# Moving the MLP stages of a recommendation tower to later quarters of a software pipeline

### What does this kernel compute?

```python
e = stack([tbl_f[ids[:, f]] for f in range(26)], axis=1)          # gathers
x = layer_norm(dense_t @ Wd.T, gd, bd)                            # 256 -> 128
y = layer_norm(einsum('bnd,ed->bne', e, Ws), gs, bs)              # 64 -> 128
y = layer_norm(einsum('bne,pn->bep', y, Wsi), gsi, bsi)           # 26 -> 32
T = concatenate([x[:, None, :], swapaxes(y, 1, 2)], axis=1)       # 33 vectors
Z = einsum('bnd,bmd->bnm', T, T)                                  # gram
out = layer_norm(Z[:, tril] @ Wl.T, gl, bl) * mask                # 528 -> 512, 384 kept
h = maximum(concatenate([out, dense_t], 1) @ W_top1 + b_top1, 0)  # 640 rows of W_top1 count
h = maximum(h @ W_top2 + b_top2, 0)                               # 512 -> 256
y = h @ W_top3                                                    # 256 -> 1
```

### Which lines change?

Layer 1 moves from quarters 15 and 16 to 18 and 19, layer 2 from 18 to 20, layer 3 from 19 to 21 and the store from 20 to 22. On TensorE, layer 2 now stands ahead of the pair transposes, and the transposes back (`interact_back`) stand between the projection and the second half of layer 1, no longer at the start of the quarter. Layer 2 writes the first half of `b_l1`, layer 3 writes `b_l0`. The first relu pair, the scale of the interaction and the copy of its transposes move to the end of ScalarE's quarter. The waits that guard the two banks change with that.

```diff
-LAYER1 = 15
-LAYER2 = 18
-LAYER3 = 19
-STORE = 20
+LAYER1 = 18
+LAYER2 = 20
+LAYER3 = 21
+STORE = 22
 # TensorE
             def pair_rows(t):
-                after(pe, h1_relued, 4 * (t - 1) + 2)
+                after(pe, zz_copied, t)
             def interact(t):
                 pe.wait_ge(zt_copied, 2 * (t + 1))
-                after(pe, h1_relued, 4 * t)
                 after(pe, h2_relued, 2 * (t - 1))
             def interact_back(t):
                 pe.wait_ge(z_ready, t + 1)
+                after(pe, h1_relued, 4 * (t - 1) + 2)
+                after(pe, y_copied, t - 1)
             def layer1(t, k):
                 pe.wait_ge(zz_copied, t + 1)
-                if k == 1:
+                if k == 0:
+                    pe.wait_ge(zt_copied, 2 * min(t + 2, T))
                     after(pe, y_copied, t)
+                else:
+                    pe.wait_ge(z_ready, min(t + 2, T))
             def layer2(t):
-
                 pe.wait_ge(h1_relued, 4 * (t + 1))
-                pe.wait_ge(z_ready, min(t + 2, T))
-                        last = nc.tensor.matmul(b_l1[:, (m + 2) * P:(m + 3) * P], ...
+                        last = nc.tensor.matmul(b_l1[:, m * P:(m + 1) * P], ...
             def layer3(t):
                 pe.wait_ge(h2_relued, 2 * (t + 1))
+                pe.wait_ge(zt_copied, 2 * min(t + 3, T))
+                pe.wait_ge(zz_copied, min(t + 2, T))
-                    last = nc.tensor.matmul(b_l1[:, 0:P], ...
+                    last = nc.tensor.matmul(b_l0[:, 0:P], ...
 # TensorE's loop over h
-                if (t := tile(h, INTERACT_BACK)) is not None:
-                    interact_back(t)
                 if ab:
                     transposes(*ab)
...
                     project(*bc)
+                if (t := tile(h, LAYER2)) is not None:
+                    layer2(t)
                 if (t := tile(h, PAIRS)) is not None:
                     pair_rows(t)
...
                     layer1(t, 0)
+                if (t := tile(h, INTERACT_BACK)) is not None:
+                    interact_back(t)
                 if (t := tile(h, LAYER1 + 1)) is not None:
                     layer1(t, 1)
-                if (t := tile(h, LAYER2)) is not None:
-                    layer2(t)
 # ScalarE's loop over h
                     copy_embt(*ab)
-                if (t := tile(h, LAYER1 + 1)) is not None:
-                    relu1(t, 0)
...
                     copy_mixed(*bc)
-                if (t := tile(h, INTERACT_NORM)) is not None:
-                    scale_o(t)
                 if (last := part(h, PROJECT + 2)):
                     copy_zs(*last)
-                if (t := tile(h, INTERACT_BACK)) is not None:
-                    copy_z(t)
...
                     copy_y(t)
+                if (t := tile(h, LAYER1)) is not None:
+                    relu1(t, 0)
+                if (t := tile(h, INTERACT_NORM)) is not None:
+                    scale_o(t)
+                if (t := tile(h, INTERACT_BACK)) is not None:
+                    copy_z(t)
                 if (t := tile(h, LAYER1 + 1)) is not None:
                     relu1(t, 1)
                 if (t := tile(h, DENSE_NORM)) is not None:
                     scale_x(t)
```

More of the change, by code:

```diff
@@ L419, in layer2 @@
                 pe.wait_ge(h1_relued, 4 * (t + 1))
-                pe.wait_ge(z_ready, min(t + 2, T))
                 for m in range(2):
                     for c in range(4):
-                        last = nc.tensor.matmul(b_l1[:, (m + 2) * P:(m + 3) * P], w2[:, c, m * P:(m + 1) * P], h1[:, c, :],
+                        last = nc.tensor.matmul(b_l1[:, m * P:(m + 1) * P], w2[:, c, m * P:(m + 1) * P], h1[:, c, :],
                                                 start=(c == 0), stop=(c == 3))
@@ L428, in layer3 @@
                 pe.wait_ge(h2_relued, 2 * (t + 1))
+                pe.wait_ge(zt_copied, 2 * min(t + 3, T))
+                pe.wait_ge(zz_copied, min(t + 2, T))
                 for c in range(2):
-                    last = nc.tensor.matmul(b_l1[:, 0:P], w3p[:, c, :], h2[:, c, :], start=(c == 0), stop=(c == 1))
+                    last = nc.tensor.matmul(b_l0[:, 0:P], w3p[:, c, :], h2[:, c, :], start=(c == 0), stop=(c == 1))
                 last.then_inc(y_done, 1)
@@ L587, in relu2 @@
                 for m in range(2):
-                    nc.scalar.activation(h2[:, m, :], b_l1[:, (m + 2) * P:(m + 3) * P], ACT.Relu, bias=b2[:, m:m + 1]).then_inc(h2_relued, 1)
+                    nc.scalar.activation(h2[:, m, :], b_l1[:, m * P:(m + 1) * P], ACT.Relu, bias=b2[:, m:m + 1]).then_inc(h2_relued, 1)
             def copy_y(t):
                 act.wait_ge(y_done, t + 1)
-                nc.scalar.activation(y_sb[:, t, :], b_l1[0:1, 0:P], ACT.Copy).then_inc(y_copied, 1)
+                nc.scalar.activation(y_sb[:, t, :], b_l0[0:1, 0:P], ACT.Copy).then_inc(y_copied, 1)
             for h in range(QUARTERS):
```

### Where does the old version spend its time?

One profiled execution on the slowest core, in us unless ns is written; L12 is line 12 of the kernel. 1 busy time (PEld: TensorE's weight loads), 2 busy tenths in 40 slices (PEclk: granted clock), 3 DMA queues, 4 the chain that ended last, 5 costly groups with the idle time before them and its releaser, 6 DMA issues.

```text
span 621.9 us, 17561 instructions
## 1 busy us (share of the span) xinstructions
PE 522.8 (84%) x6955; PEld 390.4 (63%) x6955; DVE 518.9 (83%) x1073; ACT 295.7 (48%) x730; POOL 403.4 (65%) x422
## 2 busy tenths in 40 slices
PE   1462777689999999999999999999899899988886
PEld 1352555547676767676767676676767577756566
DVE  3499689999999999999998989898989789996610
ACT  0410243545555546464645465555546364635422
POOL 6777775777777777777777777777777777400000
PEclk9955877899999999999999999999999899998999
DMA  7311111111111111111111121111111111100000
GB/s 181 104 25 33 27 29 30 27 35 27 35 29 35 28 37 28 36 27 27 38 27 36 27 38 28 35 29 37 27 38 28 27 27 27 20 1 2 1 1 2
DMA packets 22609, 20.22 MB, mean 33 GB/s; under 512 B 12016, under 2 KB 14720, under 8 KB 22528
## 3 DMA queue, kind: packets, MB, share of 16 engines
q0 software_dynamic: 13312, 13.66, 12.3%
q1 hardware_dynamic: 8400, 4.33, 2.7%
q10 hardware_dynamic: 816, 1.11, 0.6%
HBM read 19.07 MB, written 0.01 MB: 31 GB/s over the span
## 4 chain that ended last, share of the span: by engine, by line
PE 41%; DVE 21%; issue 15%; POOL 9%; ACT 8%; DMA 4%; SPq 2%; ACTq 0%; DVEq 0%; POOLq 0%
POOL emb L255 9%; PE b_y L342 7%; PE b_l L397 7%; PE b_l L414 6%; PE b_l L423 5%; PE b_z L354 4%; DVE nrm L774 3%; DVE V L807 3%; DMA emb<-in_tbl,idx 3%; PE b_mix L330 3%; ACT mixed L501 3%; PE b_a L312 2%; DVE yb L789 2%; DVE byn L784 2%; PE b_a L321 2%
## 5 line engine op out<-in xcount | busy, mean ns | idle before, releaser
L255 POOL DMA_INDIRECT emb<-in_tbl,idx x416 | 402.7, 968 | 132.8 <-issue 117.6
L506 ACT ACTIVATE sq<-yb 128x1024 f32<-128x1024 f32 x64 | 67.7, 1057 | 154.8 <-DVE yb L789 154.8
L789 DVE TENSOR_TENSOR yb<-b_y,bias_y 128x1024 f32<-128x1024 f32 x64 | 78.1, 1220 | 20.3 <-PE b_y L342 19.8
L342 PE MATMUL b_y<-mixed,projw 64*128 64x512 f32 x256 | 74.0, 655 | 24.2 <-ACT mixed L501 24.1
L807 DVE TENSOR_TENSOR V<-yb,rstd_y 128x256 f32<-128x256 f32 x256 | 91.9, 422 | 2.2
L796 DVE TENSOR_REDUCE var_y<-sq 128x32 f32<-128x1024 f32 x64 | 77.8, 1216 | 7.0 <-ACT sq L506 5.6
L397 PE MATMUL b_l<-wlt,zt 128*128 128x512 f32 x160 | 72.9, 602 | 0.8 <-issue 0.8
L330 PE MATMUL b_mix<-mix,byn 128*128 128x128 f32 x512 | 72.3, 287 | 0.0
L321 PE MATMUL b_a<-gram_w,embt 128*128 128x128 f32 x416 | 64.7, 298 | 6.0 <-ACT embt L490 5.2
L490 ACT ACTIVATE embt<-b_a 128x512 f32<-128x512 f32 (+1 forms) x64 | 33.0, 516 | 76.6 <-PE b_a L312 76.5
L354 PEld LDWEIGHTS b_z<-V 128*32 128x32 f32 x4096 | 46.0, 111 | 34.5 <-issue 17.8
(11 more groups left out here) (131 smaller groups left out, 686.8 us busy)
## 6 DMA issues: line engine op xcount, KB each, us to landing
emb<-in_tbl,idx POOLq DMA_INDIRECT x416, 2.5
dense<-in_r_dense_t SPq DMA_DIRECT2D x16, 128.0 KB, 2.2
V<-in_L_rec_Wl ACTq DMA_DIRECT2D x1, 1056.0 KB, 5.2
w<-in_W_top SPq DMA_DIRECT2D x2, 512.0 KB, 6.4
w<-in_W_top SPq DMA_DIRECT2D x1, 768.0 KB, 5.3
out_y<-y_sb SPq DMA_DIRECT2D x16, 0.5 KB
idx<-in_ids SPq DMA_DIRECT2D x1, 195.0 KB, 5.1
wd<-in_L_rec_Wd SPq DMA_DIRECT2D x1, 128.0 KB
```

Of the source, the lines that this page charges most:

```text
L255: pool.indirect_dma_start(out=emb[t % 2][:, f, :], out_offset=None, in_=tables[f], in_offset=bass.IndirectOffsetOnAxis(ap=idx[:, t, f:f + ...
L342: last = nc.tensor.matmul(b_y[:, j2, :], projw[r, :], mixed[c % 2][r, :], start=True, stop=True, tile_position=(64 * j2, 0))
L789: nc.vector.tensor_tensor(yb[c % 2][:, :, :, :].rearrange("e h s p -> e (h s) p"), b_y[:, :, :].rearrange("e h (s p) -> e (h s) p", p=NP), ...
```

### What were the times without the change?

| what | us |
|---|---|
| median of three runs | 621.76 (621.75 to 624.07) |
| the profiled execution's own time | 624.07 |
| its span | 621.9 |
| TensorE (PE) busy | 522.8 (84%) |
| VectorE (DVE) busy | 518.9 (83%) |
| GpSimd (POOL) busy | 403.4 (65%) |
| ScalarE (ACT) busy | 295.7 (48%) |

### Did it help?

Slower: a run takes 0.82% more time than it did.

The changed kernel takes 627.4 us, median of four runs (625.97 to 629.1), against 621.75 us for the kernel before beside it: a ratio of 1.0082, 95% interval 1.0052 to 1.0112. The profiled execution has a span of 626.9 us (before: 621.9) and nearly the same mean granted clock, 0.946 (0.948).

The account below looks back on a forecast made before the run. The prediction took GpSimd's gathers to pace the kernel and the drain to decide the change: 4.5 - 1 + 2 - 1 = +4.5 us on 621.8 us, so 626.3 us, between 620.5 and 631.

Parts of the forecast that it names:

- No change in the steady part: Between 120 and 540 us: a new order on TensorE and ScalarE gives GpSimd nothing; no change, at most 1 or 2 us.
- GpSimd as the sole pace: Between 120 and 540 us: GpSimd paces the kernel with 328 gathers, 1.28 us each, about 33 us a tile.
- slack of some 2 us a tile: Steady part: the small new stalls, such as the scale of x behind the relus, fall into this slack.
- Up to the last gram the moved work balances: Drain, up to the last gram: the moved pieces balance, so the sum has no term for them.
- About 1 us less ahead of the last interaction: Layer 1 of tile 14 gives way to half of layer 1 and layer 2 of tile 13: about 1 us less at best.
- Behind the last interaction: Layer 1 of tile 14 adds 4.5 us, overlapping the norm about 1 us; serial relu, scale, transpose and copy add some 2 us.
- The layers of tile 15 themselves: End of the drain: these layers stay serial, 4.48 and 2.06 us.
- The range and the chances: Whole kernel: 620.5 to 631 us; faster by over 0.5% 0.15, within 0.5% 0.25, slower by over 0.5% 0.60.
- The strongest way to be not slower: Steady part: fewer waits in the projection chain and on GpSimd give back 5 us, leaving 621.5 us; no chance of its own.

### Why was the prediction right, and which of its terms were off?

**The main cause.** The change made the kernel 0.8% slower (627.4 us against 621.75), and the loss is made in the drain. The drain is what is left when the last gram, the last product of the 33 vectors, is done. The MLP of each tile was put two to three quarters later, so half of layer 1 and all of layer 2 of tile 13, which used to run ahead of the last gram, now run behind it, and more of the chain there is serial. From the last gram to the last layer 3 it took 27.33 us before and 33.76 us after: 4.45 us more work of TensorE (21.80 to 26.25 us) and 2.0 us more of its idle time. The last gram itself came 1.5 us earlier, which leaves the 5.0 us between the two profiles. With the change made for the last five of 16 tiles alone, that way was 33.75 us and the kernel 0.97% slower (0.63 to 1.32%): the full loss, with eleven tiles left as they were.

**No change in the steady part: right.** The prediction held that the gathers on GpSimd pace the kernel there, 328 in 420 us, 1.28 us each, so that a new order on TensorE and ScalarE gives nothing and costs nothing. TensorE had 6.0 us less work between 120 and 540 us, and the last gather still started at 537.3 us (before 536.1). The change did bring a new stall, 8.3 us in which TensorE waited for the scaled x that now stands behind the relus. With the scale moved ahead of them this wait fell to 1.7 us, TensorE's wait for gathered rows rose from 6.2 to 14.1 us, and the kernel was still 0.69% slower than before (0.37 to 1.02%). The new wait was real, and it cost nothing that these runs can tell. The Trainium skill has the reason why the gathers' issue is GpSimd's own work ("GPSIMD Engine Reference", section "4. When to use GPSIMD": a DMA issued through it has its descriptors generated by a pair of its cores); this case's trace agrees that each takes the engine's time, mostly 0.94 us busy and 0.3 us to the next.

**GpSimd as the sole pace: too strong.** The prediction gave the other engines slack of some 2 us a tile. With 28 of the 416 gathers left out, up to 35.8 us could have gone, and the kernel before became 7.5 us faster, 0.5 us for each of the 14 tiles concerned. Then GpSimd waited 33.0 us for the grams where it had waited 8.3. TensorE and VectorE, busy 93% and 92%, stand only half a microsecond a tile behind it. The size was off, the sign and what followed from it were not: old and new order reached the last gram at 582.34 and 582.83 us in that setting too.

**Up to the last gram the moved work balances: off by 1.5 us.** The last gram came that much earlier (592.10 to 590.61 us), a term that the sum had at nothing. In the kernel before, layer 2 of tile 13 stood ahead of it and had waited there 1.47 us for the scale of tile 14; that wait is gone.

**About 1 us less ahead of the last interaction: right.** From last gram to last interaction 9.39 us became 8.60. Some 0.45 us of that is layer 3 of tile 13, which went behind the last interaction and is missing in the next term.

**Behind the last interaction: too small.** The sum had 4.5 us for layer 1 of tile 14, 1 us off for its overlap with the norm, and 2 us for relu, scale, transposes and copies in series, 5.5 us. Measured were 7.2 us (17.94 to 25.16 us from the last interaction to the last layer 3). Left out were layer 3 of tile 13 and the copies of y that layer 1 now waits for: 0.46 us of layer 3, and two gaps of 0.45 us ahead of layer 1. Layer 1 of tile 14 itself took 4.73 us. The layers of tile 15 themselves did not change: 8.11 and 8.18 us from layer 1 to layer 3.

**The range and the chances.** Predicted were 626.3 us, 1.1 us too few. Between the two profiles the loss is 5.0 us where the sum has 4.5, and that closeness is in part luck: the tail behind the last interaction was 1.7 us longer than in the sum and the last gram 1.5 us earlier, and the two nearly cancel. The strongest way to be not slower, 5 us given back in the steady part, did not come about: the handoffs there were not what paced it.

**What the partial undoing adds.** With tile 14 alone put back close to its old places the kernel was 0.27% slower than before (0.06 to 0.49%), not 0.8%. By the two ratios that is 3.4 us back. Against a kernel with the changed drain that was timed beside it, it is 2.6 us. Its one trace shows 1.3 us, and by an estimate from the 4.72 us of the changed kernel 2.7 if layer 1 of tile 15 had kept the full clock. TensorE's idle time in the drain went back to 5.4 us (7.5 changed, 5.5 before), while the work of tile 13 stayed behind the last gram. A run with tile 13 put back too is missing, so that its work makes up the rest is read from the traces and not shown by a run.

### What carries over to other kernels?

When stages of a software pipeline are put later, take the price from the drain: list what is left behind the last piece of the pacing work, before and after, and follow it in series. Here, work taken off TensorE in a steady part that another engine paces was no gain, while the same work added to the drain was paid for. A new wait in the steady part isn't the cause of a loss merely because its size fits. Take it away and look for where its microseconds come up again.

### What did the runs show of the hardware that was not expected?

- TensorE's granted clock fell behind the last gather, at places that differed from one execution to the next. In the kernel before and in the changed one TensorE had been idle 2.7 and 2.9 us ahead of the projection at 561 us, and from 562.5 to 564 us the clock was 0.50; layer 2 of the kernel before took 3.42 us there and 2.02 elsewhere. In the kernel with tile 14 at its old places a second fall came behind the last interaction. By windows (start, end, length, then busy time of PE, PEld, DVE, ACT, POOL, then clock and DMA), TensorE was busy 1.20 of the 2 us before it:

```profile
607.00:609.00 2.00, 1.20 (x7) 0.80 (x7) 0.00 (x0) 0.58 (x2) 0.00 (x0) 0.99 0.00 0
609.00:611.00 2.00, 1.68 (x8) 1.71 (x9) 0.00 (x0) 0.18 (x1) 0.00 (x0) 0.50 0.00 0
```

In the changed kernel TensorE was busy 0.81 of the same 2 us, which is less, and the clock stayed at 1.00 up to 613 us. The half clock is 1.2 GHz of 2.4. The Trainium skill ("TensorE: Matmul & The Clock Gate", section "What's actually happening") has the same two levels and lets the clock go by how busy TensorE has been of late; the granted clock here agrees on the levels.

- Executions of these kernels differ by some microseconds before the steady part begins. The last gather started at 533.2 us in the kernel with tile 14 at its old places and at 536.1 to 537.4 us in the others with all gathers. Up to 120 us, GpSimd waited 0.3 us for grams in the former and 4.6 us in the kernel before, with TensorE's clock at 0.89 and 0.80 from 60 to 120 us. The 25 timed runs of the kernel before beside four of the experiments lie between 620.84 and 627.18 us, 6.3 us apart, more than the loss that was looked for. That the ramp makes this spread is seen in these few traces and not shown. Counted from the last gram, four kernels with the changed drain agree within 0.02 us (33.75 to 33.77). That is why the cause could be read from the drain and not from the spans.
